# Graph attention: three key groups turned by DMA instead of four, five by TensorE, and exp in the order of the pieces

### Which function is being tuned?

```python
q = x @ Wq.T + bq                       # x: 4096 x 128, float32
k = x @ Wk.T + bk
v = x @ Wv.T + bv
scores = q @ k.T / sqrt(128)            # 4096 x 4096
scores = where(adj > 0, scores, -9e15)  # adj: 4096 x 4096, int32
att = softmax(scores, axis=-1) @ v
return layernorm(x + elu(att))
```

### Which lines change?

The second row buffer that DMA turns holds one group (512 keys) in place of two, so DMA turns groups 0, 1 and 2, and TensorE turns groups 3 to 7. `T_AT` gives the step at which each of these five is transposed (8 and 10 are steps 0 and 2 of the period after), and ScalarE and VectorE take its high and low part one step later. ScalarE takes exp of pieces 0, 1, 2, 3 in this order, in steps 1, 3, 5, 7, where it took 0, 2, 1, 3. The products with v go through the groups in a new order, one group a step. The turn of the second row buffer now comes at the end of the period in which its exp is taken, where it came early in the period after.

```diff
-BY_DMA = 2
-PE_GROUPS = 4
-PV_ORDER = (4, 5, 0, 1, 6, 7, 2, 3)
-EXP_ORDER = (0, 2, 1, 3)
+DMA_COLS = (PIECE, BANK,)
+BY_DMA = len(DMA_COLS)
+FIRST_PE = sum(DMA_COLS) // BANK
+PE_GROUPS = STEPS - FIRST_PE
+T_AT = {3: 4, 4: 6, 5: 7, 6: 8, 7: 10}
+PV_ORDER = (3, 4, 5, 6, 0, 7, 1, 2)
...
-            return PIECES * i + EXP_ORDER.index(c) + 1
+            return PIECES * i + c + 1
+
+        def bank_of(s, g):
+
+            return (PE_GROUPS * s + g - FIRST_PE) % 2
...
-                if turns_c1:
-                    turn(p - 2, n, 1)
                 if stores:
                     store(p - 4, n)
                 if loads:
                     load_piece(p + 2, n, 0, False)
+                if loads:
                     load_piece(p + 2, n, 1, False)
-                if turns_c0:
+                if turns:
                     turn(p - 1, 1 - n, 0)
                 if loads:
                     load_piece(p + 2, n, 2, False)
+                if turns:
+                    turn(p - 1, 1 - n, 1)
...
-                nc.gpsimd.tensor_tensor(p_rows[c][:, PIECE:], s_sb[s][:, c * PIECE:(c + 1) * PIECE], p_rows[c][:, 0:PIECE],
+                w = DMA_COLS[c]
+                nc.gpsimd.tensor_tensor(p_rows[c][:, w:], s_sb[s][:, c * PIECE:c * PIECE + w], p_rows[c][:, 0:w],
...
-                    if j == 1 and has_2:
-                        high_part(p - 2, 6, not warm and p == 2)
-                    if j == 1 and has_1:
-                        exp_piece(p - 1, 1 - n, 0)
+                    for g in range(FIRST_PE, STEPS):
+                        if T_AT[g] + 1 == j + STEPS and has_2:
+                            high_part(p - 2, n, g, not warm and p == 2)
+                        if T_AT[g] + 1 == j and has_1:
+                            high_part(p - 1, 1 - n, g, not warm and p == 1)
                     if j == 2 and has_1:
                         high_rows(p - 1, 1 - n, 0, not warm and p == 1)
+                    if j == 4 and has_1:
+                        high_rows(p - 1, 1 - n, 1, not warm and p == 1)
+                    if j % 2 == 1 and has_1:
+                        exp_piece(p - 1, 1 - n, j // 2)
...
-                    if j == 6 and has_1:
-                        high_rows(p - 1, 1 - n, 1, not warm and p == 1)
...
-                    if j == 1 and has_2:
-                        low_part(p - 2, 6)
-                    if j == 3 and has_2:
-                        low_part(p - 2, 7)
-                    if j == 5 and has_1:
-                        low_part(p - 1, 4)
-                    if j == 7 and has_1:
-                        low_part(p - 1, 5)
+                    for g in range(FIRST_PE, STEPS):
+                        if T_AT[g] + 1 == j + STEPS and has_2:
+                            low_part(p - 2, n, g)
+                        if T_AT[g] + 1 == j and has_1:
+                            low_part(p - 1, 1 - n, g)
...
-                    if j == 0 and has_2:
-                        transposes(p - 2, n, 6, False)
-                    if j == 2 and has_2:
-                        transposes(p - 2, n, 7, False)
-                    if j == 4 and has_1:
-                        transposes(p - 1, 1 - n, 4, not warm)
-                    if j == 6 and has_1:
-                        transposes(p - 1, 1 - n, 5, not warm)
+                    for g in range(FIRST_PE, STEPS):
+                        if T_AT[g] == j + STEPS and has_2:
+                            transposes(p - 2, n, g, False)
+                        if T_AT[g] == j and has_1:
+                            transposes(p - 1, 1 - n, g, not warm)
```

More of the change, by code:

```diff
@@ L73, in attention_kernel @@
         p_lo = sb("p_lo", [P, PE_GROUPS, BANK], F16)
-        p_rows = [sb(f"p_rows{c}", [P, 2 * PIECE], F16) for c in range(BY_DMA)]
-        p_turned = [[sb(f"p_turned{c}_{n}", [P, 2 * PIECE // P, P], F16) for n in range(2)] for c in range(BY_DMA)]
+        p_rows = [sb(f"p_rows{c}", [P, 2 * DMA_COLS[c]], F16) for c in range(BY_DMA)]
+        p_turned = [[sb(f"p_turned{c}_{n}", [P, 2 * DMA_COLS[c] // P, P], F16) for n in range(2)] for c in range(BY_DMA)]
         max_raw = sb("max_raw", [P, 2], F32)
@@ L216, in turn, with period @@
                 sp.dma_start_transpose(p_turned[c][s][:, :, :], p_rows[c][:, :]).then_inc(turned[c], 16)
-            def period(p, n, head=True, turns_c1=True, stores=True, loads=True, turns_c0=True):
+            def period(p, n, head=True, turns=True, stores=True, loads=True):
                 if head:
                     load_piece(p + 1, 1 - n, 3, False)
-                if turns_c1:
-                    turn(p - 2, n, 1)
                 if stores:
@@ L232, in period @@
                     load_piece(p + 2, n, 2, False)
+                if turns:
+                    turn(p - 1, 1 - n, 1)
             load(0, 0)
             load(1, 1)
-            period(0, 0, head=False, turns_c1=False, stores=False, turns_c0=False)
-            period(1, 1, turns_c1=False, stores=False)
+            period(0, 0, head=False, turns=False, stores=False)
+            period(1, 1, stores=False)
             period(2, 0, stores=False)
@@ L245, in _ @@
             period(TILES, 0, head=False, loads=False)
-            period(TILES + 1, 1, head=False, loads=False, turns_c0=False)
+            period(TILES + 1, 1, head=False, turns=False, loads=False)
             for i in range(TILES - 2, TILES):
@@ L376, in exp_piece @@
             def exp_piece(i, s, c):
-                if c == EXP_ORDER[0]:
+                if c == 0:
                     act.wait_ge(max_ready, i + 1)
@@ L382, in exp_piece, with high_part @@
                                      bias=neg_max[:, s:s + 1]).then_inc(exp_done, 1)
-            def high_part(i, g, first):
-                act.wait_ge(pt_ready, PE_GROUPS * i + g - PE_GROUPS + 1)
+            def high_part(i, s, g, first):
+                k = g - FIRST_PE
+                act.wait_ge(pt_ready, PE_GROUPS * i + k + 1)
                 if not first:
                     act.wait_ge(pv_done, pv_count(i - 1, g))
-                nc.scalar.activation(p_hi[:, g - PE_GROUPS, :], ps_t[g % 2][:, :], ACT.Copy).then_inc(phi_ready, 1)
+                nc.scalar.activation(p_hi[:, k, :], ps_t[bank_of(s, g)][:, :], ACT.Copy).then_inc(phi_ready, 1)
             def high_rows(i, s, c, first):
+                w = DMA_COLS[c]
                 act.wait_ge(exp_done, exp_count(i, c))
@@ L395, in high_rows @@
                     act.wait_ge(turned[c], 16 * i)
-                nc.scalar.activation(p_rows[c][:, 0:PIECE], s_sb[s][:, c * PIECE:(c + 1) * PIECE], ACT.Copy).then_inc(rows_hi, 1)
+                nc.scalar.activation(p_rows[c][:, 0:w], s_sb[s][:, c * PIECE:c * PIECE + w], ACT.Copy).then_inc(rows_hi, 1)
             def attention(i, s):
@@ L429, in period @@
                         attention(p - 3, 1 - n)
-                    if j == 1 and has_2:
-                        high_part(p - 2, 6, not warm and p == 2)
-                    if j == 1 and has_1:
-                        exp_piece(p - 1, 1 - n, 0)
+                    for g in range(FIRST_PE, STEPS):
[3 more added lines that the diff above has]
+                            high_part(p - 1, 1 - n, g, not warm and p == 1)
                     if j == 2 and has_1:
                         high_rows(p - 1, 1 - n, 0, not warm and p == 1)
+                    if j == 4 and has_1:
+                        high_rows(p - 1, 1 - n, 1, not warm and p == 1)
+                    if j % 2 == 1 and has_1:
+                        exp_piece(p - 1, 1 - n, j // 2)
                     if j == 2 and has_3:
                         elu_exp(p - 3, 1 - n)
-                    if j == 3 and has_2:
-                        high_part(p - 2, 7, not warm and p == 2)
-                    if j == 3 and has_1:
-                        exp_piece(p - 1, 1 - n, 2)
                     if j == 4 and has_3:
                         row_sum(p - 3, 1 - n)
-                    if j == 5 and has_1:
-                        high_part(p - 1, 4, not warm and p == 1)
-                        exp_piece(p - 1, 1 - n, 1)
-                    if j == 6 and has_1:
-                        high_rows(p - 1, 1 - n, 1, not warm and p == 1)
                     if j == 6 and has_3:
                         square_sum(p - 3, 1 - n)
-                    if j == 7 and has_1:
-                        high_part(p - 1, 5, not warm and p == 1)
-                        exp_piece(p - 1, 1 - n, 3)
             period(0, 0, has_1=False, has_2=False, has_3=False, warm=False)
@@ L492, in masked_piece @@
                         dve.wait_ge(rows_lo, BY_DMA * (i - 2) + c + 1)
-                    else:
-                        dve.wait_ge(pt_ready, PE_GROUPS * (i - 2) + 2 * (c - BY_DMA) + 2)
+                    if 2 * c + 1 >= FIRST_PE:
+                        dve.wait_ge(pt_ready, PE_GROUPS * (i - 2) + 2 * c + 2 - FIRST_PE)
                 dve.wait_ge(mask_ready, PIECES * i + c + 1)
@@ L508, in row_max, with low_part @@
```

(33 more changed lines are left out.)

### What did one profiled run look like?

The page is one execution under the profiler, slowest core; times in us unless marked ns, Lnnn a source line. Parts: engine busy times, 40 slices in busy tenths (PEclk is TensorE's granted clock), DMA queues, the critical chain, the costliest instruction groups (busy, mean ns, idle before and its releaser), DMA issues.

```text
span 489.0 us, 11195 instructions
## 1 busy us (share of the span) xinstructions
PE 432.7 (89%) x3459; PEld 306.3 (63%) x3459; DVE 374.1 (77%) x624; ACT 358.5 (73%) x618; POOL 301.3 (62%) x436
## 2 busy tenths in 40 slices
PE   5998789898989899898989899898989899999862
PEld 3564557665766667666666666665766666667651
DVE  0859786888788988788888888788888888888520
ACT  3768577777787777777778777877788777877972
POOL 0064266667666676667766676667666677666774
PEclk9999999999999999999999999999999999999995
DMA  8745999999999999999999999999999999996350
GB/s 243 294 129 138 249 195 245 237 216 216 246 224 233 226 248 235 244 217 237 254 216 231 223 249 229 244 235 216 248 225 246 212 251 241 234 243 136 77 107 24
DMA packets 161196, 105.29 MB, mean 215 GB/s; under 512 B 136096, under 2 KB 144800, under 8 KB 161184
## 3 DMA queue, kind: packets, MB, share of 16 engines
q1 hardware_dynamic: 160752, 105.07, 91.6%
q10 hardware_dynamic: 432, 0.07, 0.1%
HBM read 69.47 MB, written 2.10 MB: 146 GB/s over the span
## 4 chain that ended last, share of the span: by engine, by line
SPq 63%; PE 11%; issue 9%; DMA 8%; ACT 4%; POOL 2%; DVE 2%; ACTq 0%; POOLq 0%; DVEq 0%
SPq L216 50%; SPq L202 9%; DMA p_turned<-p_rows 7%; SPq L210 2%; ACT scores L381 2%; PE ps_t L563 2%; PE ps_out L653 1%; PE ps_out L574 1%; POOL p_rows L272 1%; DMA x_rows<-in_x_dram 1%; PE ps_out L563 1%; PE ps_scores L618 1%; PE ps_scores L616 1%; PE ps_scores L617 1%; DVE scores L498 1%
## 5 line engine op out<-in xcount | busy, mean ns | idle before, releaser
L381 ACT ACTIVATE scores<-scores,neg_max 128x1024 f32<-128x1024 f32 x128 | 146.1, 1141 | 17.1 <-DVE neg_max L507 17.1
L498 DVE CUSTOM_DVE_ANT_0 scores<-ps_scores,adj 128x1024 f32<-128x1024 f32 x128 | 156.0, 1219 | 2.3 <-issue 0.2
L512 DVE TENSOR_TENSOR p_lo<-ps_t,p_hi 128x512 f16<-128x512 f32 x128 | 88.2, 689 | 79.7 <-ACT p_hi L389 74.9
L272 POOL TENSOR_TENSOR p_rows<-scores,p_rows 128x1024 f16<-128x1024 f32 x64 | 137.5, 2148 | 14.6 <-ACT p_rows L396 14.6
L653 PE MATMUL ps_out<-v_parts,p_turned 128*128 128x257 f16 x512 | 101.1, 277 | 34.1 <-DMA p_turned<-p_rows 33.6
L389 ACT ACTIVATE p_hi<-ps_t 128x512 f16<-128x512 f32 x128 | 75.9, 593 | 73.1 <-PE ps_t L630 72.4
L484 DVE TENSOR_SCALAR adj<-adj 128x1024 f32<-128x1024 int32 x128 | 126.9, 991 | 0.0
L653 PE MATMUL ps_out<-v_parts,p_hi 128*128 128x257 f16 x512 | 99.7, 274 | 1.5 <-DVE p_lo L512 1.5
L616 PE MATMUL ps_scores<-k_hi,q_hi 128*128 128x512 f16 x256 | 96.7, 378 | 0.5 <-DVE max_parts L498 0.5
L618 PE MATMUL ps_scores<-k_hi,q_lo 128*128 128x512 f16 x256 | 97.0, 379 | 0.0
L617 PE MATMUL ps_scores<-k_lo,q_hi 128*128 128x512 f16 x256 | 96.9, 378 | 0.0
(11 more groups left out here) (56 smaller groups left out, 397.7 us busy)
## 6 DMA issues: line engine op xcount, KB each, us to landing
adj<-in_adj_dram SPq DMA_DIRECT2D x128, 512.0 KB, 5.4
x_rows<-in_x_dram SPq DMA_DIRECT2D x4, 512.0 KB, 6.1
out_dram<-y_out SPq DMA_DIRECT2D x32, 64.0 KB, 2.0
p_turned<-p_rows SPq DMA_TRANSPOSE x64, 7.0
w_rows<-in_L_gnn_Wk_dram SPq DMA_DIRECT2D x1, 64.0 KB, 4.3
bv_rows<-in_L_gnn_bv_dram ACTq DMA_DIRECT2D x1, 64.0 KB, 4.4
w_rows<-in_L_gnn_Wq_dram SPq DMA_DIRECT2D x1, 64.0 KB, 4.0
w_rows<-in_L_gnn_Wv_dram SPq DMA_DIRECT2D x1, 64.0 KB, 4.2
```

What stands on the lines that cost most here:

```text
L272: nc.gpsimd.tensor_tensor(p_rows[c][:, PIECE:], s_sb[s][:, c * PIECE:(c + 1) * PIECE], p_rows[c][:, 0:PIECE], ALU.subtract).then_inc(rows_ ...
L381: nc.scalar.activation(s_sb[s][:, cols], s_sb[s][:, cols], ACT.Exp, bias=neg_max[:, s:s + 1]).then_inc(exp_done, 1)
L498: nc.vector.tensor_tensor_reduce(out=s_sb[s][:, cols], in0=ps_scores[c % 2][:, :], in1=mask_sb[s][:, cols], scale=SCALE, scalar=-3.0e38, o ...
L512: nc.vector.tensor_tensor(p_lo[:, g - PE_GROUPS, :], ps_t[g % 2][:, :], p_hi[:, g - PE_GROUPS, :], ALU.subtract).then_inc(plo_ready, 1)
```

### What were the times without the change?

| | |
|---|---|
| time, median of 3 runs (lowest to highest) | 488.73 us (485.84 to 488.90) |
| the profiled execution's own time / its span | 490.74 us / 489.0 us |
| TensorE matmul busy | 432.7 us (89%) |
| VectorE busy | 374.1 us (77%) |
| ScalarE busy | 358.5 us (73%) |
| GpSimd busy | 301.3 us (62%) |
| DMA queue of loads, turns and stores, share of 16 engines | 91.6% |
| chain that ended last: queue of SyncE / TensorE / DMA | 63% / 11% / 8% |

### What did the forecast say?

The prediction took SyncE's queue to bound the steady stretch, then TensorE at 13.6 - 1.1 + 0.6 = 13.1 us a tile; 0.5 us saved over some 31 tiles, about 16 us, gave 472 us, range 463 to 482 us.

### Did it help?

Run time went down by 6.0%.

The changed kernel takes 459.09 us, median of 10 runs (457.62 to 459.56), beside 488.17 us for the kernel before, median of 10 runs (485.84 to 491.60). The ratio is 0.940, with a 95% interval of 0.9375 to 0.9427: 29 us or 6.0% faster. The profiled execution took 458.83 us, with a span of 457.0 us.

A forecast was written before the change was run, and what follows sets the result against it.

The forecast's parts named there:

- The queue of SyncE leads before and not after.: Steady stretch: SyncE's queue works without a pause, 13.8 us between turns; after the change it needs some 11.3 us.
- half a turn gives back 2.4 us of the queue: SyncE's queue: a turn holds it 4.8 to 5.3 us; halving the second saves about 2.4 us a tile.
- TensorE loses its 1.1 us of waiting a tile.: TensorE, steady stretch: waits for turned blocks, 11.1 us in 140 us, about 1.1 us a tile, go away.
- TensorE gains 0.6 us for the fifth group.: TensorE: one more group of four transposes, 24.6 us over 41 groups, adds 0.6 us a tile.
- Once the queue no longer leads, TensorE's order of work does.: Steady tiles after the change: TensorE's order of work is the new bound, at 13.1 us a tile.
- an even trade: ScalarE: half a row copy is exchanged for a copy out of PSUM, evenly.
- The reservation that no more is to be gained: All engines: they then stand close together, and transposes come right behind their piece's exp, so no more gain is expected.
- VectorE has 2.3 us of waiting a tile to take a fifth subtraction.: VectorE: it gains a subtraction of 0.69 us but has been waiting 23.8 us, about 2.3 us a tile.
- The way to the other side: VectorE's in-order work: waits stay, 31 times 0.69 us come on top, about 510 us; slower by over 1%, chance 0.05.

### Why was the prediction right on the direction and wrong on the size?

The prediction gave 472 us (463 to 482) by 16 us of gain; the gain was 29 us, and 459 us lies below the range. Its sum for a tile (128 rows of queries) was 13.6 us, less 1.1 us of TensorE's waiting, plus 0.6 us for the fifth group: 0.5 us gained. The step that failed is the size of these two terms: the runs show about 1.5 us and 0.44 us, so 1.0 us gained. Beside that, the step that TensorE leads once the queue of SyncE no longer does was right for this change and not for the reason given.

**The main cause of the outcome: two limits were removed at once, and either one left in place holds the kernel.** The kernel before was held by the transfers, the turns (DMA transposes of a row buffer) and loads on the queue of SyncE: with the second turn made whole again in the changed kernel, everything else as changed, it took 493.6 us, no faster than before. Close behind stood a loop: row maximum, exp, transposes on TensorE, the rest of its scores, the next row maximum. With the second turn halved alone the kernel took 479.3 us, 13.40 us a tile, held by this loop. It was long because VectorE's mask operation, which prepares `adj` of the next tile and stands ahead of the maximum, took 2.03 us while GpSimd's 2.13 us row subtraction ran; in the changed kernel the subtraction has half the columns, takes 1.16 us, and the mask operation 0.69 us.

Two kernels show that this is the cause. With the half turn and the half subtraction (and ScalarE's copy ahead of it, half too), everything else as before, the kernel took 449.3 us; with the half turn and the maximum moved ahead of the mask operation, the subtraction whole, 450.4 us. From there the fifth group on TensorE leads to the 459 us of the change: the tiles are 12.75 and 12.30 us, an estimate of 14 us over 31 tiles. (The profiled executions, from which the tiles are read, took 458.8 and 445.5 us, 13 us apart; the medians, on different chips, are 10 us apart.) That the loop would also hold the changed kernel, with its new order and steps, if its subtraction were whole was not run.

Point by point:

- *The queue of SyncE leads before and not after.* Right, in direction and as a cause: its share of the chain that ended last went from 63% to 0%. That half a turn gives back 2.4 us of the queue, if its time goes with its size, was too small, and the time does not go with the size: the half turn holds the queue for 1.24 us, the whole one held it for 4.9 us, and the whole turn of the other row buffer holds it for 4.1 us on average in the changed kernel.
- *TensorE loses its 1.1 us of waiting a tile.* This is the term that was sized too small, and its ground was incomplete. By TensorE's own steps (1.32 us a step without transposes, 1.76 us with, by the starts of the score matmuls) four transposed groups make 4 x 1.32 + 4 x 1.76 = 12.32 us, against 13.8 us a tile: 1.48 us was to be had, and not 1.1. Busy time counts the end of the last matmul before a wait as work, though the next one could already run under it: at 231.32 us in the kernel before, a matmul began 0.91 us after the one ahead of it, in place of 0.22 us without a wait, so 0.69 us were lost, and 0.53 us are listed as idle.
- *TensorE gains 0.6 us for the fifth group.* Too large: the busy time of a group of four transposes (0.60 us) includes the end of the last one (0.16 us), under which the next matmul already runs. A step with transposes is 1.76 - 1.32 = 0.44 us longer, and the tiles of the runs with four and five groups differ by 0.45 us. With both terms right the same sum gives 13.8 - 1.48 + 0.44 = 12.76 us a tile, and 12.75 us were measured.
- *Once the queue no longer leads, TensorE's order of work does.* This step failed as it was argued, and that TensorE led in the end (busy for 280.00 of 280 us) was luck. With the second turn alone cut to half the waits for turned blocks went to 0.1 us in 140 us, and TensorE then waited 8.6 us for exp. It leads in the changed kernel because the change also halves GpSimd's subtraction, which the prediction did not name at all; it spoke only of ScalarE's half copy, an even trade (right: ScalarE was busy for 358.5 us before and 356.5 us after), and the run that kept that copy whole but took the maximum first, 450.4 us, shows that the copy was not the matter. The reservation that no more is to be gained, because the transposes come right behind the exp of their pieces, did not hold either: from 180 to 320 us they wait 0.0 us for exp in the changed kernel.
- *VectorE has 2.3 us of waiting a tile to take a fifth subtraction.* Right: its wait for the high parts fell to 14.1 us in the 140 us. The mask operations, 1018 ns on average before and 863 ns after, paid for the fifth subtraction: VectorE's busy time stayed at 374 us.
- *The way to the other side, VectorE's waits staying as they are under a fifth subtraction, 510 us,* did not come about, for the same reason.
- *The order of exp* was left out of the sum, rightly: the change with the old order took 461.3 us, on another chip, so the order is worth 2 to 3 us at most.

### What carries over to other kernels?

When a wait is taken away, look for the loop that closes next: follow one tile through the engines until it comes back to its own start, and add up what stands in that loop, including work for other tiles that the program only happens to place ahead of the result that everyone waits for. A small operation there (here a mask for the next tile ahead of a row maximum) can be worth 27 to 29 us, and the profile of before names it only as a mean of 1018 ns for an operation that takes 0.69 us alone. Price a group of matmuls by the distance of the steps around it, with and without it, and not by its busy time.

### What did the runs show of the hardware that was not expected?

- VectorE's mask operation, in place on an SBUF tile, takes 0.69 us alone, and 1.69 to 2.03 us beside the long subtraction of GpSimd or 0.94 us beside the short one, when that subtraction, with both inputs in SBUF, has begun before it; in three runs with the second turn cut to half it ends 0.54 to 0.55 us after the subtraction ends, whether that is the long one (which ended at 251.48 and 237.90 us of its run) or the short one (246.44 us). VectorE's operation on scores, with one input in PSUM, kept its 1.2 us beside the same subtraction. The Trainium skill, page "SBUF — State Buffer", section "SBUF: two separate sides", says that VectorE and GpSimd share one pair of ports by an exclusive lock: a VectorE operation in a mode that uses both of its ports, or with two SBUF inputs against a GpSimd operation that reads SBUF, or the GpSimd operation, whichever starts first, holds the pair for the whole instruction, and the other blocks fully. In which mode the mask operation runs no run here shows, but the trace agrees that it is held up like this: what is left of it at the end of the subtraction does not depend on how long the subtraction ran beside it. The 0.55 us is 0.14 us short of the 0.69 us it takes alone, which these runs do not explain (spans on GpSimd are rough).
- What a DMA transpose holds of SyncE's queue depends on what else the DMA engines move: 4.3 to 6.0 us for a whole turn before, 1.3 to 3.5 us with half of the loads left out (95 to 400 us in both), and 1.24 to 1.25 us for nearly every half turn in the kernels that had one. From 110 to 390 us the DMA share was 1.00 before, 0.94 with the second turn alone cut to half and 0.71 with half of the loads; times the tile that is 13.8, 12.6 and 9.5 us of DMA time a tile. So half a turn (0.262 MB a tile, by the bytes moved) is worth 1.2 us, 4.5 us per MB, and half of the loads (1.05 MB a tile) 4.3 us, 4.1 us per MB. The Trainium skill, page "Advanced Engine Details and Errata", section "X-Bar Transpose (TRN2)", says that transposing DMAs are as fast as regular ones. These two figures, an estimate from shares that are given to hundredths, differ by about a tenth, which is within what rounding of the shares allows for the smaller one.
